# TensorE's attention blocks in a hardware loop in place of unrolled code

**Trace summary.** One profiled execution on the slowest core, in us unless ns is written; L12 is line 12 of the kernel. 1 busy time (PEld: TensorE's weight loads), 2 busy tenths in 40 slices (PEclk: granted clock), 3 DMA queues, 4 the chain that ended last, 5 costly groups with the idle time before them and its releaser, 6 DMA issues. The chain is left out here.

```text
span 2096.7 us, 40463 instructions
## 1 busy us (share of the span) xinstructions
PE 1914.3 (91%) x12708; PEld 1358.4 (65%) x12709; DVE 1612.7 (77%) x2737; ACT 1476.0 (70%) x2084; POOL 1091.8 (52%) x675
## 2 busy tenths in 40 slices
PE   5999999899999899999999999999899999982897
PEld 3777777466666566666666666666656666662676
DVE  5443442899989888899898798998888998986664
ACT  3333333799989888889898798988878998983111
POOL 1000000866666566666666566666656666633554
PEclk9999999999999999999999999999999999995899
DMA  4445545899999999999999999999999999996343
GB/s 153 147 140 165 162 141 163 181 191 189 189 170 186 194 212 181 172 187 191 175 189 217 192 182 176 186 190 178 206 210 170 186 190 171 188 187 181 112 144 95
DMA packets 1090389, 369.09 MB, mean 176 GB/s; under 512 B 979070, under 2 KB 1069694, under 8 KB 1090176
## 3 DMA queue, kind: packets, MB, share of 16 engines
q1 hardware_dynamic: 1083776, 347.65, 83.8%
q0 software_dynamic: 6400, 18.92, 2.8%
HBM read 72.84 MB, written 60.85 MB: 64 GB/s over the span
## 5 line engine op out<-in xcount | busy, mean ns | idle before, releaser
L719 POOL TENSOR_TENSOR a_pos<-bias_by_column,bias_by_row 128x1024 f32<-128x1024 f32 x512 | 973.1, 1901 | 847.0 <-DVE a_tops L891 511.7
L907 DVE SCALAR_TENSOR_TENSOR a_r<-a_pair,a_r 128x1024 f16<-128x1024 f32 x512 | 624.9, 1221 | 127.9 <-ACT a_r L849 102.5
L839 ACT ACTIVATE a_pair<-a_rows,a_neg_top,scales 128x1024 f32<-128x1024 f32 x512 | 619.6, 1210 | 85.4 <-DVE a_tops L891 64.3
L891 DVE CUSTOM_DVE_ANT_0 a_rows<-a_pair,a_pos 128x1024 f32<-128x1024 f32 x512 | 623.6, 1218 | 49.5 <-PE a_pair L69 35.5
L849 ACT ACTIVATE a_r<-a_pair 128x1024 f16<-128x1024 f32 x512 | 522.5, 1020 | 65.8 <-ACT a_pair L839 30.3
L67 PE MATMUL a_o<-a_p,a_v 128*128 128x256 f16 x1792 | 492.1, 275 | 31.2 <-DMA a_p<-a_r 31.0
L68 PE MATMUL a_o<-a_p,a_v 128*128 128x256 f16 x1792 | 492.2, 275 | 0.0
L69 PE MATMUL a_o<-a_p,a_v 128*128 128x256 f16 x1792 | 492.0, 275 | 0.0
L67 PE MATMUL a_pair<-k,q 128*128 128x512 f16 x1024 | 393.6, 384 | 57.3 <-DVE a_r L907 45.1
L69 PE MATMUL a_pair<-k,q 128*128 128x512 f16 x1024 | 393.5, 384 | 0.0
L68 PE MATMUL a_pair<-k,q 128*128 128x512 f16 x1024 | 393.2, 384 | 0.0
(11 more groups left out here) (154 smaller groups left out, 2377.0 us busy)
## 6 DMA issues: line engine op xcount, KB each, us to landing
rel_products<-p_rel SPq DMA_DIRECT2D x32, 512.0 KB, 3.1
p_x<-x_t SPq DMA_DIRECT2D x8, 1024.0 KB, 5.7
q_halves<-p_out SPq DMA_DIRECT2D x32, 256.0 KB, 2.6
k_halves<-p_out SPq DMA_DIRECT2D x32, 256.0 KB, 2.6
v_halves<-p_out SPq DMA_DIRECT2D x32, 256.0 KB, 2.3
q<-q_halves SPq DMA_DIRECT2D x32, 256.0 KB, 3.9
k<-k_halves SPq DMA_DIRECT2D x16, 512.0 KB, 5.2
a_v<-v_halves SPq DMA_DIRECT2D x16, 512.0 KB, 5.1
```

Source lines behind the costliest of these rows:

```text
L719: pool.tensor_tensor(pos[c][:, :].rearrange("p (x y) -> p x y", y=SIDE), lw[own][:, k, :].unsqueeze(1).to_broadcast([P, CH // SIDE, SIDE]) ...
L839: act.activation(weights_of(like, s)[:, :], rows[s][:, :], ACT.Exp, bias=neg_top[:, t:t + 1], scale=scales[:, TRUE_LOGITS:TRUE_LOGITS + 1] ...
L891: dve.tensor_tensor_reduce(rows[s][:, :], score_of(like, s)[:, :], pos[c][:, :], 1.0, -3.0e38, ALU.add, ALU.max, tops[:, t, c:c + 1]) \
L907: dve.scalar_tensor_tensor(out=r_both[c][:, :, 1, :], in0=weights_of(like, s)[:, :].rearrange("p (j k) -> p j k", k=P), scalar=2.0 ** P_UP ...
```

**Timings so far.**

- time, median of 3 runs: 2101.07 us (2098.53 to 2106.46)
- the profiled execution's own time: 2098.53 us
- its span: 2096.7 us
- instructions: 40463
- TensorE (PE) busy: 1914.3 us, 91%
- VectorE (DVE) busy: 1612.7 us, 77%
- ScalarE (ACT) busy: 1476.0 us, 70%
- GpSimd (POOL) busy: 1091.8 us, 52%
- mean granted TensorE clock: 0.974 of full speed
- instruction queues: q8 1.54 MB, 0.3%; q14 0.97 MB, 0.1%

**Task.**

```python
qkv = jnp.einsum('oc,bchw->bohw', w_qkv, fmap)            # fmap = _ln_c(x)
q, k, v = map(to_heads, jnp.split(qkv, 3, axis=1))
q = q * SCALE
sim = jnp.einsum('bhid,bhjd->bhij', q, k)
sim = sim + rel_pos_bias(q, rel_height, rel_width)
attn = jax.nn.softmax(sim, axis=-1)
out = jnp.einsum('bhij,bhjd->bhid', attn, v)
...
x = x + _L0_conv_ref(_ln_c(x), L0_conv_w_qkv, L0_conv_rel_height, L0_conv_rel_width)
t = _to_tokens(x)
t = t + _L0_ffn_ref(_ln_t(t), L0_ffn_W)                   # out += (bin == k) * (t @ W[k]), k = 0..7
```

**Modification.** TensorE's 66 unrolled calls of `one` in `attend` become one call of `all_blocks`, the function that the other three compute engines already use. TensorE then has four peeled blocks, a loop of ten laps whose body is six blocks, and two draining calls. In the loop `n` is a register expression, so the values of the waits are computed from a register; the buffers and the order of the instructions stay the same.

```diff
                 pe.wait_ge(ident_ready, 1)
-                for n in range(NBLK + 2):
-                    one(n, n, n // LAP)
+                all_blocks(pe, one)
```

**After the run.** New time over old: 1.0068, so slower.

| | before | changed |
|---|---|---|
| median of 12 runs, us | 2101.11 | 2115.86 |
| range, us | 2095.55 to 2107.04 | 2108.73 to 2120.73 |
| ratio to before | | 1.0068 (1.0054 to 1.0083) |
| instructions | 40463 | 41174 |
| packets of the instruction queue q8 | 94 | 121 |

What follows compares the result with a forecast made beforehand. It took TensorE, VectorE and the DMA engines as all nearly full where the change acts. To 2101 us it added 2 us for jumps and 2 us for register waits, giving 2105 us, likely between 2095 and 2126.

Steps and rivals of the forecast that it cites:

- the register waits: Attention's weighing matmuls: 0.02 us for each of some 60 blocks' eight steps, 10 us at most, perhaps 2 us not absorbed.
- a jump stops TensorE for about 2.3 us: At the loop's nine jumps back: 2.3 us each, as ScalarE's same loop shows; 21 us if all nine were exposed.
- TensorE's jump would fall into its wait for VectorE: At the loop's end, near 587 us: jump hidden in TensorE's 4.27 us wait, leaving 0 to 0.5 us each, together 2 us.
- The way to the other side: At the nine jumps: fetches of three engines meet, stalls line up, nine times 2.3 us gives 2122 us; slower 0.35.
- A small misreading: In attention, TensorE's idle time stands mostly before a step's first score product, waiting for VectorE's low halves: 35.5 us, 500 to 1800 us.

**Why the prediction was right in direction and range but too small in its cost.**

The forecast was 2105 us, most likely within half a per cent of the kernel before; measured were 2115.86 us against 2101.11, a ratio of 1.0068 (1.0054 to 1.0083). The cost was foreseen as 4 us and was 14, beyond the half per cent that had the larger chance (0.54, slower 0.35). The time lay in the range of 2095 to 2126 us, but by luck as far as the working goes: the range reached up for nine stops paid in full (2122 us), not for the cost that came.

**The main cause.** Each of the nine jumps back of TensorE's loop stops it at the end of a block, ahead of the first step of the next, and that step's turned tails are what ScalarE needs as soon as it comes out of its own jump. Unrolled, TensorE had no jump and did this step while ScalarE and VectorE were stopped at theirs; at the lap's end near 1303 us it turned the tails 0.8 us before ScalarE went on. In the loop it turned them 3.3 us after, ScalarE waited 2.50 us for them, and ScalarE's rounding and VectorE's next low half came later for it. With the jump moved only past that step's scores and turned tails, the kernel took 2102.55 us, 1.0015 of the kernel before (1.0001 to 1.0028). Scaled from its eight jumps to nine, 3.6 of the 14.3 us remain: some 11 us hang on what stands ahead of the jump. The scores were not what was missing at that lap's end: in the changed kernel they ended at 1315.9, and VectorE came out of its own stop at 1316.98 with another operation to do first.

Not all of the 11 us are waits for turned tails. The two profiled executions took 2117.96 and 2098.53 us, 19.4 us apart. At the nine lap ends VectorE's second low half followed the first 9.0 us later in sum (29.5 against 20.5 us), which is the wait for the tails handed on; 4.8 of these 9.0 us arose at two jumps, where a second stop of TensorE of 2.7 and 3.0 us stood ahead of the turned tails. With the jump behind the turned tails this part was nothing. The other large part is VectorE's own stops, 37.6 us before and 48.4 us in the changed kernel. With the jump behind the turned tails they were 42.7 us. Why they shrink with the place of TensorE's jump was not isolated.

**That the register waits cost next to nothing** (2 us foreseen) was right. With every wait of the 60 blocks on a register and one jump in place of nine the kernel took 2099.90 us, 0.9981 of the kernel before.

**That a jump stops TensorE for about 2.3 us**, taken from ScalarE's gaps in the same loop, was too little. TensorE's first gap was 3.7 us in the mean, and at eight of the nine jumps the first scores after it were followed by a second of 1.4 us, ahead of the turned tails. This second one wasn't in the forecast at all. ScalarE's own nine gaps grew too, from 20.6 to 35.5 us in sum, and the stops of three engines meeting is a likely reason for part of it: with the jump inside the first step TensorE jumps at eight of ScalarE's nine jumps, where ScalarE's gaps are 3.1 to 4.2 us, and at the ninth, where TensorE doesn't, the gap is 1.8 us. This is not proof, since ScalarE's gaps range from 1.7 to 3.3 us with TensorE unrolled, and sum up to 26.1 us with TensorE's jumps three blocks away from them.

**That TensorE's jump would fall into its wait for VectorE** is the step that failed. The forecast read the timeline near 587 us as TensorE having "just ended its block" when it began to wait 4.27 us. The lines ahead of that wait, in the kernel before, say otherwise:

```profile
584.06 0.38 PE L67 MATMUL a_pair<-k,q 128*128 128x512 f16 x1
...
585.36 0.39 PE L793 MATMUL a_turn<-a_ident_half,a_r 128*128 128x128 f16 x4
...
586.78 0.27 PE L69 MATMUL a_o<-a_p_tail,a_v 128*128 128x256 f16 x1
```

Tails are turned in even steps only and a block ends with step 7, so this is step 0 of the next block. Its first score product starts at 584.06 and the wait at 587.06: the loop's end lies 3 us ahead of the wait, not at it. For a jump that does stand there the forecast's working nearly holds. With TensorE's jumps moved one step later, into the wait, the kernel took 2105.94 us, 1.0021 (1.0010 to 1.0032), 0.6 us per jump where I had counted 0 to 0.5.

**The way to the other side**, stops that line up behind each other and give 2122 us, was the nearer picture, and still not the whole of it. With the jumps three blocks away from those of the others the kernel took 2142.74 us, 1.0200, or 5.3 us per jump. At the end of the block it is 1.6 us, two thirds less, as much of TensorE's stop falls into the time in which the others are stopped too. With the jumps one step before the block's end it is 1.5 us each (2111.67 us, 1.0058): VectorE's wait for scores, 2.83 us at the jump looked at, comes on top, but its own gap and ScalarE's become shorter.

A small misreading had no part in it: the forecast put TensorE's idle time in attention mostly down to waits for VectorE's low halves. Beside those 35.5 us, its weighing waited 30.7 us for the DMA transposes (500 to 1800 us).

A page of the Trainium skill bears on why the jump costs microseconds. "Advanced Engine Details and Errata", section "Control Flow Timing", puts a compare-and-branch at about 108 ns. The gap of 3.35 us ahead of the first score is some thirty times that, and 27 more packets of instructions were moved, so the branch alone does not account for it. The same page, section "ISA Cache", gives TensorE 128 KB in lines of 16 KB, 256 instructions each. The packets of q8 agree, 1.54 MB in 94, some 16 KB each. As an estimate from that page, the attention body, 6 blocks of 162 matmuls with a weight load each, 1944 instructions, fills 7.6 of 8 lines before its register instructions, and the projection's, 2 x 208 matmuls with their loads, 3.3; the projection's jumps show no idle time ahead of its products (0.0). No run here changed the size of a body alone, so that the refetching of instructions is the cause of the stop is likely and not shown.

**What stays open.** How the 3 us that remain with the jump behind the turned tails divide between longer stops, later weighing and the rest wasn't isolated. Nor was why the kernel with one jump is slightly faster than the one without any, and why a second gap follows the first. The runs with eight jumps also have their last lap unrolled, which the figures per jump allow for only by the count.

**To carry to other kernels.**

When a loop replaces unrolled code on one of several coupled engines, look at what the engine did at the program point of the jump, not at the nearest wait: find the operations between the loop's end and that wait, and ask who needs them next. Place the jump behind them. If the other engines jump too, keep the jumps near each other: here a jump three blocks away from theirs cost 5.3 us, and one within a step of theirs 0.4 to 1.6 us.

**What the runs showed of the hardware.**

In the changed kernel a jump back in TensorE's attention loop gave a stop of 2.5 to 4.8 us, at eight of nine jumps a second one of up to 3.0 us six matmuls later, and three more packets of some 16 KB in the instruction queue. With the jump behind the turned tails there was one stop of 1.9 to 5.4 us, and 14 more packets for eight jumps (108 against 94). The projection's loop on the same engine showed no idle time ahead of its products. Between the unrolled kernel and the changed one ScalarE's stops at its own jumps became longer, from 2.3 to 3.9 us in the mean (20.6 / 9 to 35.5 / 9).

After a stop of 3.22 us, at one jump of the kernel with the jumps half a lap away, TensorE's granted clock was 0.61 in the next 6 us, against 1.00 in the 7 us before: 1.2 GHz for part of that time, which adds to the price of a stop. It does not follow each stop: in the changed kernel, after stops of 3.35 and 1.74 us, it was 1.00 from 1317 to 1323 us.
